# The last, half-full gate/up tile: gate and up columns in one weight operand

### Which function is being tuned?

```python
    def _L0_ffn_ref(x, w_gate, w_up, w_down):
        # x (1, 2048, 1024); w_gate, w_up (2752, 1024); w_down (1024, 2752)
        xf = x.astype(jnp.float32) / 128.0
        gate = jnp.einsum('bsh,ih->bsi', xf, w_gate)
        up = jnp.einsum('bsh,ih->bsi', xf, w_up)
        inter = jax.nn.silu(gate) * up
        inter_q = jnp.trunc(jnp.clip(inter * 128.0, -128.0, 127.0)).astype(jnp.int8)
        down = jnp.einsum('bsi,hi->bsh', inter_q.astype(jnp.float32), w_down)
        out = jnp.trunc(jnp.clip(down * 128.0, -128.0, 127.0)).astype(jnp.int8)
        return out
...
    h = _layernorm(x, axis=-1) * (1 + cb) + sb
    x = x + gb * _L0_ffn_ref(h, L0_ffn_w_gate, L0_ffn_w_up, L0_ffn_w_down)
```

### What was edited?

The last tile's weights become 64 gate and 64 up columns side by side, in one operand. Each token block then takes one group of 24 matmuls, which leaves gate in PSUM rows 0 to 63 and up in rows 64 to 127 of one bank. ScalarE and VectorE work on 64 rows in this tile. Its second weight half is neither loaded nor split. The down stage waits for the last gate group where it waited for the last up group.

```diff
+def load_last_gate_up(sp, raw, wg_t, wu_t, loaded):
+
+    for n, wt in enumerate((wg_t, wu_t)):
+        sp.dma_start(raw[:, 0:HALF_W].rearrange("p (k a c) -> p k a c", a=2, c=LASTI)[:, :, n, :],
+                     wt.rearrange("(k p) n -> p k n", p=P)[:, :, INTER - LASTI:INTER]).then_inc(loaded, 16)
...
+        def weight_halves(i):
+
+            return 1 if is_last(i) else 2
+
+        def rows_of(last):
+            return slice(0, LASTI) if last else slice(0, P)
...
         @block.scalar
             def tile(i, j, h, last):
+                r = rows_of(last)
...
-                    nc.scalar.activation(sig[:], gp[n % 2][:], ACT.Sigmoid, scale=1.0 / 128.0).then_inc(sig_done, 1)
+                    nc.scalar.activation(sig[r], gp[n % 2][r], ACT.Sigmoid, scale=1.0 / 128.0).then_inc(sig_done, 1)
...
-                        for m in range(2):
+                        for m in range(weight_halves(i + 1)):
                             gu.weights_hi(act, i + 1, 1 - j, m)
...
-                    v.wait_ge(u_acc, n + 2 + i * QB)
-                    ln.link(nc.vector.tensor_tensor(rnd[:], up[n % 2][:], rnd[:], ALU.mult))
+                    if last:
+                        ln.link(nc.vector.tensor_tensor(rnd[r], gp[n % 2][LASTI:P], rnd[r], ALU.mult))
+                    else:
+                        v.wait_ge(u_acc, n + 2 + i * QB)
+                        ln.link(nc.vector.tensor_tensor(rnd[:], up[n % 2][:], rnd[:], ALU.mult))
...
-                    for m, (acc, done) in enumerate(((gp, g_acc), (up, u_acc))):
+                    for m, (acc, done) in enumerate(((gp, g_acc), (up, u_acc))[0:weight_halves(i)]):
...
-    return {"acc": (u_acc, 1 + QB * IT), ...
+    return {"acc": (g_acc, QB * IT), ...
```

More of the change, by code:

```diff
@@ L1546, in is_first, with is_last @@
             return isinstance(i, int) and i == 0
+        def is_last(i):
+            return isinstance(i, int) and i == IT - 1
+        def weight_halves(i):
+            return 1 if is_last(i) else 2
+        def rows_of(last):
+            return slice(0, LASTI) if last else slice(0, P)
         def store_inter(eng, i, last):
-            rows = slice(P - LASTI, P) if last else slice(0, P)
+            rows = rows_of(last)
             for n in range(QB):
                 eng.wait_ge(out_done, n + 2 + i * QB)
-                eng.dma_start(inter_dram[i, 0:LASTI if last else P, n * NB:(n + 1) * NB], out[n % 2][rows, :]
+                eng.dma_start(inter_dram[i, rows, n * NB:(n + 1) * NB], out[n % 2][rows, :]
                               ).then_inc(last_stored if last else out_stored, 16)
@@ L1557, in load_w @@
             def load_w(i, j):
-                first = INTER - P if isinstance(i, int) and i == IT - 1 else i * P
-                load_gate_up(sp, gu.raw[j], wg_t, wu_t, first, gu.loaded[j])
+                if is_last(i):
+                    load_last_gate_up(sp, gu.raw[j], wg_t, wu_t, gu.loaded[j])
+                else:
+                    load_gate_up(sp, gu.raw[j], wg_t, wu_t, i * P, gu.loaded[j])
             def load_lo(t):
@@ L1613, in tile @@
                     act.wait_ge(val_done, n + 3 + i * QB)
-                    nc.scalar.activation(mag[:], val[:], ACT.Abs)
-                    nc.scalar.activation(sgn[:], val[:], ACT.Sign).then_inc(parts_done, 1)
+                    nc.scalar.activation(mag[r], val[r], ACT.Abs)
+                    nc.scalar.activation(sgn[r], val[r], ACT.Sign).then_inc(parts_done, 1)
                     if n == 1 and not last:
@@ L1640, in tile @@
                     v.wait_ge(out_done, n + 1 + i * QB)
-                    ln.link(nc.vector.scalar_tensor_tensor(out=rnd[:], in0=gp[n % 2][:], scalar=1.0 / 128.0,
-                                                           in1=sig[:], op0=ALU.mult, op1=ALU.mult))
-                    v.wait_ge(u_acc, n + 2 + i * QB)
-                    ln.link(nc.vector.tensor_tensor(rnd[:], up[n % 2][:], rnd[:], ALU.mult))
-                    nc.vector.tensor_scalar(val[:], rnd[:], 127.0, -128.0, ALU.min, ALU.max).then_inc(val_done, 1)
+                    ln.link(nc.vector.scalar_tensor_tensor(out=rnd[r], in0=gp[n % 2][r], scalar=1.0 / 128.0,
+                                                           in1=sig[r], op0=ALU.mult, op1=ALU.mult))
+                    if last:
+                        ln.link(nc.vector.tensor_tensor(rnd[r], gp[n % 2][LASTI:P], rnd[r], ALU.mult))
+                    else:
+                        v.wait_ge(u_acc, n + 2 + i * QB)
+                        ln.link(nc.vector.tensor_tensor(rnd[:], up[n % 2][:], rnd[:], ALU.mult))
+                    nc.vector.tensor_scalar(val[r], rnd[r], 127.0, -128.0, ALU.min, ALU.max).then_inc(val_done, 1)
                     if is_first(i) and n == 0:
@@ L1650, in tile @@
                     v.wait_ge(parts_done, n + 1 + i * QB)
-                    ln.link(nc.vector.tensor_scalar(rnd[:], mag[:], RNE, -RNE, ALU.add, ALU.add))
+                    ln.link(nc.vector.tensor_scalar(rnd[r], mag[r], RNE, -RNE, ALU.add, ALU.add))
                     if n == 1 and last:
@@ L1657, in tile @@
                         v.wait_ge(out_stored, n * 16 + i * (QB * 16))
-                    trunc_tail(nc, v, ln, out[n % 2][:], rnd[:], mag[:], sgn[:], val[:]).then_inc(out_done, 1)
+                    trunc_tail(nc, v, ln, out[n % 2][r], rnd[r], mag[r], sgn[r], val[r]).then_inc(out_done, 1)
                     if n == 1 and not last:
-                        for m in range(2):
+                        for m in range(weight_halves(i + 1)):
                             gu.weights_lo(v, i + 1, 1 - j, m)
@@ L1696, in _ @@
             tiles(pe, tile)
-    return {"acc": (u_acc, 1 + QB * IT), "val2": (val_done, 1 + QB * IT), "val3": (val_done, 2 + QB * IT),
+    return {"acc": (g_acc, QB * IT), "val2": (val_done, 1 + QB * IT), "val3": (val_done, 2 + QB * IT),
             "stored": (last_stored, 16 * QB), "out": (out_done, 1 + QB * IT)}
```

### What did one profiled run look like?

The page is one execution under the profiler, slowest core; times in us unless marked ns, Lnnn a source line. Parts: engine busy times, 40 slices in busy tenths (PEclk is TensorE's granted clock), DMA queues, the critical chain, the costliest instruction groups (busy, mean ns, idle before and its releaser), DMA issues.

```text
span 3479.9 us, 45592 instructions
## 1 busy us (share of the span) xinstructions
PE 3429.6 (99%) x17128; PEld 2307.6 (66%) x17128; DVE 2245.6 (65%) x3761; ACT 1598.8 (46%) x3009; POOL 1635.8 (47%) x728
## 2 busy tenths in 40 slices
PE   7999999999999999999999999999999999999999
PEld 5787455555555555555555478888888888888787
DVE  5766777777777777777777288544444444443727
ACT  3211566666666666666666623222222222214544
POOL 1223788988998898898899800000000000001010
PEclk9999999999999999999999999999999999999999
DMA  6666655556555555656555645511111111013212
GB/s 236 197 204 207 152 105 115 119 109 124 105 124 111 109 121 109 124 106 125 107 107 117 144 157 185 157 30 30 30 30 30 30 30 31 26 42 122 98 64 88
DMA packets 197445, 370.50 MB, mean 106 GB/s; under 512 B 42192, under 2 KB 119504, under 8 KB 178832
## 3 DMA queue, kind: packets, MB, share of 16 engines
q0 software_dynamic: 39712, 203.97, 25.6%
q1 hardware_dynamic: 154096, 157.84, 16.2%
q10 hardware_dynamic: 3456, 6.29, 0.6%
HBM read 168.42 MB, written 64.87 MB: 67 GB/s over the span
## 4 chain that ended last, share of the span: by engine, by line
PE 89%; DMA 4%; DVE 3%; POOL 2%; ACT 1%; issue 1%; SPq 0%; DVEq 0%; ACTq 0%; POOLq 0%
PE att_scores L1107 15%; PE gu_gate_acc L1688 14%; PE gu_up_acc L1688 14%; PE att_scores_T L1121 13%; PE att_y_acc L1132 13%; PE down_acc L2036 4%; PE down_acc L2011 4%; PE wo_acc L1405 4%; PE qkv_qk_acc L629 3%; PE att_den_acc L822 2%; POOL att_exp_pair L950 1%; DMA qkv_wqkv_raw<-in_wmod 1%; ACT qkv_h_affine L346 1%; DMA att_exp_pair<-att_exp_pair 1%; DMA qkv_wmod_lo<-in_wmod 1%
## 5 line engine op out<-in xcount | busy, mean ns | idle before, releaser
L1040 DVE TENSOR_REDUCE att_chunk_max<-att_scores 128x1 f32<-128x512 f32 x1984 | 1212.4, 680 | 348.1 <-PE att_scores L1107 348.0
L1011 ACT ACTIVATE att_exp<-att_scores_T 128x512 f32<-128x512 f32 x2048 | 1050.2, 620 | 445.2 <-PE att_scores_T L1121 423.1
L950 POOL TENSOR_TENSOR att_exp_pair<-att_exp 128x2048 f32<-128x2048 f32 x256 | 1198.7, 4731 | 48.5 <-ACT att_exp L1011 43.8
L1132 PE MATMUL att_y_acc<-att_exp,att_v_head 128*32 128x512 f32 x4096 | 494.4, 600 | 0.0
L1552 POOL DMA_DIRECT2D inter_scratch<-gu_inter x84 | 45.2, 538 | 853.9 <-DVE gu_inter L1446 853.9
L1107 PE MATMUL att_scores<-att_kq,att_q_stack 96*128 96x512 f32 x768 | 327.5, 431 | 1.2 <-DVEq L1086 0.7
L1107 PE MATMUL att_scores<-att_k_stack,att_q_stack 96*128 96x512 f32 x768 | 325.2, 426 | 0.9 <-DVE att_chunk_max L1040 0.5
L1121 PE MATMUL att_scores_T<-att_q_stack,att_k_stack 98*128 98x512 f32 x768 | 298.8, 411 | 2.7 <-ACT att_exp L1011 2.3
L1614 ACT ACTIVATE gu_magnitude<-gu_value 128x512 f32<-128x512 f32 x88 | 55.8, 634 | 525.6 <-DVE gu_value L1646 525.6
L1121 PE MATMUL att_scores_T<-att_q_stack,att_kq 98*128 98x512 f32 x768 | 296.3, 405 | 0.7 <-ACT att_exp L1011 0.7
L1645 DVE TENSOR_TENSOR gu_rounded<-gu_up_acc,gu_rounded 128x512 f32<-128x512 f32 x88 | 60.8, 691 | 327.1 <-PE gu_up_acc L1688 327.1
(11 more groups left out here) (244 smaller groups left out, 6145.8 us busy)
## 6 DMA issues: line engine op xcount, KB each, us to landing
att_exp_pair<-att_exp_pair POOLq DMA_DIRECT2D x128, 1024.0 KB, 7.3
att_q_stack<-q_scratch SPq DMA_DIRECT2D x72, 256.0 KB, 5.7
qkv_wqkv_raw<-in_wmod POOLq DMA_DIRECT2D x32, 512.0 KB, 4.5
shared_raw<-in_wd_t POOLq DMA_DIRECT2D x34, 256.0 KB, 3.2
qkv_x_tile<-in_x SPq DMA_DIRECT2D x16, 512.0 KB, 4.1
q_scratch<-qkv_qk_out_hi POOLq DMA_DIRECT2D x32, 256.0 KB, 3.7
q_scratch<-qkv_qk_out_lo POOLq DMA_DIRECT2D x32, 256.0 KB, 4.2
y_scratch<-att_y_out SPq DMA_DIRECT2D x32, 256.0 KB, 2.7
```

What stands on the lines that cost most here:

```text
L950: nc.gpsimd.tensor_tensor(ps[PAIR_SLOT[j]][:], pr[2 * j % NP][:], pr[(2 * j + 1) % NP][:], ALU.add).then_inc(pair_done, 1)
L1011: nc.scalar.activation(pr[k % NP][:, h * NB:(h + 1) * NB], stp[bank_of(u, c, GH * k + h)][:], ACT.Exp, scale=INV_SQRT_DH).then_inc(exp_don ...
L1040: nc.vector.reduce_max(cmax[c % 2][:, q:q + 1], turn_buffer(u, c, q)[:], AX.X).then_inc(sm_done, steps_done(u, q))
L1132: ins = nc.tensor.matmul(yp[h * DH:(h + 1) * DH, :], vg[c // QB % 2][:, k, :], pr[k % NP][:, h * NB:(h + 1) * NB], start=(k == 0), stop=(k ...
```

### How long did it take before?

| what | value |
|---|---|
| time, median of 3 | 3479.28 us |
| time of the profiled execution | 3481.58 us |
| span of the profile | 3479.9 us |
| TensorE busy (matmul) | 3429.6 us, 99% |
| VectorE busy | 2245.6 us, 65% |
| ScalarE busy | 1598.8 us, 46% |
| mean granted TensorE clock | 0.996 of full |
| gate/up stage, share of the chain | gate 14%, up 14% of the span |

### What was predicted before the run?

TensorE was taken to bound the kernel where the change acts, with VectorE's chain limiting the gain from 21.8 us removed: 3479.3 - 16.8 (chain) - 0.5 (earlier weight loads) = 3462.0 us, range 3458.5 to 3466.5.

### Did it help?

About level: a run takes 0.45% less time than it did.

| | before | after |
|---|---|---|
| median, 8 runs each | 3480.72 us | 3464.72 us |
| lowest to highest | 3477.70 to 3485.52 us | 3461.71 to 3473.93 us |
| ratio | | 0.9955, 95% interval 0.9946 to 0.9964 |
| profiled execution | 3481.58 us | 3461.71 us |
| span of the profile | 3479.9 us | 3460.0 us |

The kernel is 16.0 us faster; 17.3 us were forecast. The profiled execution after is also the fastest of its eight, so its span shows 3.9 us more gain than the medians do. The times of one kernel spread over several microseconds in the stages ahead of the change: in the seven profiles of this study the last gate/up tile begins anywhere from 3098.4 to 3104.4 us. That spread arises ahead of the gate/up stage: its first gate matmul starts between 2183.3 and 2189.3 us, and from there to the last tile all seven take 915.1 us.

What follows compares the result with a forecast made beforehand.

Steps and rivals of the forecast that it cites:

- Main cause: Last gate/up tile: TensorE loses the four up groups of 24 matmuls, 5.44 us each, 21.8 us in all.
- The limit: Last tile: VectorE's chain, 5.69 us per block and 0.72 us per weight split, lets some 16.8 us through.
- TensorE's wait: Start of the down stage: TensorE idles about 5 us for the last block's value before overwriting that bank.
- The load behind the last store: After the int8 store: the intermediate's 9.21 us load moves forward; down weight loads starting earlier give perhaps 0.5 us more.
- The clock: First down pass: idling halves TensorE's clock for 65.81 us, adding 65.8 us, giving 3528 us; slower had chance 0.02.
- The sum: Whole kernel: 3479.3 us less 16.8 us from the chain and 0.5 us from earlier weight loads, 3462.0 us.

Runs made afterwards that it cites:

- a repeated run: The changed kernel measured once more, unaltered, beside the kernel before: 3461.82 us against 3481.74 us, ratio 0.9944.
- the first series: The kernel before against the changed kernel, 8 runs each: 3480.72 and 3464.72 us; the later series, with the changed kernel repeated, gave 3481.74 and 3461.82 us.

### Why was the prediction right, and which of its sizes were off?

**Main cause.** The forecast was that TensorE loses four of eight groups, 21.8 us, and that this is where the gain comes from. With every group of the last tile run twice, and all else as changed, the kernel took 3480.94 us, against 3481.74 us before and 3461.82 us with the change in the same series. Without TensorE's shorter work nothing of the gain is left. 64 columns in place of 128 in the weights, the load and the split, and 64 rows in place of 128 in the element-wise work, gave nothing by themselves: from the start of the last tile to the middle of the first down pass that kernel took 125.1 us, against 125.4 us before, and a VectorE product over 512 elements took 0.69 us on 64 rows as on 128.

**The limit.** The forecast was that VectorE's chain takes over, at 5.69 us per block and 0.72 us per weight split, and holds part of the 21.8 us back. That is what the trace shows. The first two gate products of VectorE were 5.76 us apart, and the last block's second product began 20.26 us after the first gate product, where 20.7 us were forecast. Counted from the start of the tile, that product came 17.3 us earlier than before, where 16.8 us were forecast. With three more subtractions on VectorE ahead of the last block, TensorE's wait grew from 3.08 to 4.87 us. Two small misses lie in it: a block took 5.76 us and not 5.69 us, and the four weight splits added 2.27 us to the chain and not 2.88 us (three of them back to back took 1.88 us, 0.63 us each).

**TensorE's wait.** The wait for the last block's value was forecast at about 5 us, without a working, and measured 3.1 us in each of three profiles. Six of the eight accumulators of the down stage are free by then, so TensorE has 12 matmuls, 2.9 us, to do between its last group and the wait; the prediction names none. This did not touch the sum, which went by the moment of the value.

**The load behind the last store.** This was the mis-sized term of the sum. The prediction moved the 9.21 us load of the intermediate forward unchanged and gave 0.5 us for weight loads that start earlier. Measured, at full clock, the load took 7.1 us, 2.1 us less. With the down stage's weight loads held back until the last block's value, in a single execution, it took 8.9 us again, and the stretch from the last tile to the middle of the first down pass grew by 1.85 us. The weight loads, 1 MB of them with two gate rows, are issued on GpSimd's queue and used to overlap the load on SyncE's queue: before the change the first of them started 5.3 us ahead of it, after the change 9.8 us. The Trainium skill's page "DMA: Bandwidth & Descriptors", section "Issuing engines are not separate DMA queues", states that transfers started by different engines end on the same 16 DMA engines and interleave. By that rule, the trace agrees: the two loads are in different queues, and still 1.8 us of one (7.1 against 8.9 us) depended on when the other began.

**The clock.** The prediction named a fall of TensorE's clock as the strongest way to a slower kernel, over a whole pass of 65.8 us. The fall is real and short: in the first profile of the changed kernel the granted clock was 1.2 GHz for about 3.4 us after the 3.09 us wait, and the 52 matmuls behind the wait took 13.69 us, where they took 12.12 us at 2.4 GHz. In a repeated run the wait was as long, 3.08 us, and the clock did not fall. Between these two profiles the fall cost the end 0.8 us rather than 1.6 us, mostly as TensorE would otherwise stop for 0.46 us to wait for the loaded slice. With 14 more matmuls in place of the wait the clock stayed full, and the stretch was 0.07 us shorter than in the repeated run. The Trainium skill's page "TensorE: Matmul & The Clock Gate", section "HAM oscillation — how this bites in real kernels", describes waits between bursts of matmuls that send the array back to half its clock; the first profile shows one such case, and the second shows that the same wait need not do it.

**The sum.** From the start of the last tile to the middle of the first down pass, at full clock, the product came 17.3 us earlier and the load was 2.1 us shorter, 19.4 us in all, and 19.4 us were measured. TensorE's own account agrees: 21.76 us of matmuls gone, 3.08 us of new wait, and the wait for the slice down from 1.54 to 0.46 us give 19.8 us; its 64 matmuls ahead of the loaded slice took 0.3 us longer in two pieces than in one. With the fall it was 18.6 us. The forecast of 17.3 us lies below both, mostly by the load (1.6 us), and by 0.5 us in the chain. The medians gave 16.0 us in the first series and 19.9 us in the second. The difference between the series is 3.9 us, and this fall of the clock explains 0.8 us of it even if it was there in all runs of the first and none of the second. The rest lies outside the stretch. Seven profiles show where runs differ: the first attention matmul starts anywhere from 348.4 to 353.1 us and the first gate matmul from 2183.3 to 2189.3 us, while from there to the last tile all take 915.1 us, and behind the stretch all take 254.4 to 254.5 us. Most of the spread is thus there before attention begins; its cause was not tried. That the first median came within 1.3 us of the forecast gain is in part luck: the chain and the load by themselves gave the stretch 2.1 us more than was forecast, and the fall of the clock and the spread together took 3.4 us of them back.

### What carries over to other kernels?

When a change shortens the engine that is 100% busy, write out the next engine's chain block by block, with everything that it does between the blocks, and take the gain from when that chain delivers its last value: here this gave 16.8 us out of 21.8 us removed, and 17.3 us were measured. Then look at what the freed time starts earlier. Transfers that are released sooner get out of the way of those that the end waits for, and that was worth about 2 us here, where 0.5 us had been set down.

### What was not expected of the hardware?

- The same kernel with the same 3.1 us wait of TensorE had half its clock for 3.4 us in one profile and not in another. With the wait filled by 14 matmuls the clock stayed full; with 4.87 us of wait, 52 matmuls took 14.98 us, the slowest of all.
- The fall begins about 1 us after matmuls have started again (at 3127.4 us, restart at 3126.34 us), not within the idle time; in the run with the 4.87 us wait it was there before the restart, with a mean of 0.65 in the last idle microsecond.
- ScalarE's and VectorE's instructions take as long on 64 rows as on 128: 0.59 against 0.60 us for the sigmoid, 0.68 against 0.69 us for the gate product.
